# Rolling the middle 26 of 37 pipeline steps of a fused fast-weight attention and FFN kernel into a loop

### What is the reference?

```python
def step(W, kv):                       # scanned over 256 chunks of 16 tokens
    kc, vc = kv
    z = jnp.einsum('bhsd,bhde->bhse', kc, W)
    grad = jnp.einsum('bhsd,bhse->bhde', kc, (z - vc) * inv_n)
    return (W - LR * grad, z)
...
# k = rope(x @ Wk.T), v = x @ Wv.T; attn = layernorm(z) * ln_gamma + ln_beta, then @ Wo.T
x = _layernorm(x + attn(x))
g = jnp.einsum('th,ih->ti', x, gate_w) * gate_s      # gate_w, up_w: 1408 x 512
u = jnp.einsum('th,ih->ti', x, up_w) * up_s
out = jnp.einsum('ti,hi->th', silu(g) * u, down_w) * down_s
x = _layernorm(x + out)
```

### What does the change do?

`run`, which every engine calls to go through its ticks, writes out the ticks up to 3, then emits a hardware loop (`Fori`) over pair = 2 to 14 with two ticks in its body, 2*pair and 2*pair + 1 (ticks 4 to 29), and writes out ticks 30 to 35. In the loop the tile number is a register of the engine: each semaphore target and each DRAM row offset is `register * factor + constant`, while everything that depends on the parity of the tile (which buffer, which slot) stays a constant. The work of a tick and its order on each engine are the same. On TensorE the loop lies inside each arm of the `If`.

```diff
-        def run(tick, begin=-1):
-            for t in range(begin, NT + 4):
+        FIRST, LAST = 4, NT - 2
+
+        def run(eng, tick, begin=-1):
+            for t in range(begin, FIRST):
+                tick(Nth(t))
+            with eng.Fori(FIRST // 2, LAST // 2) as pair:
+                tick(Nth(0, pair))
+                tick(Nth(1, pair))
+            for t in range(LAST, NT + 4):
                 tick(Nth(t))
...
-            run(tick)                       # sync, gpsimd, scalar, vector
+            run(sp, tick)                   # and pool, act, dve
...
             with pe.If(inexact == 0):
-                run(lambda t: tick(t, F32R), 3)
+                run(pe, lambda t: tick(t, F32R), 3)
             with pe.Else():
-                run(lambda t: tick(t, F32), 3)
+                run(pe, lambda t: tick(t, F32), 3)
```

More of the change, by code:

```diff
@@ L416, in tick @@
                                                   bass.bass_isa.ReduceOp.max).then_inc(low_half_known, 1)
-            run(tick)
+            run(pool, tick)
         @block.scalar
@@ L532, in tick @@
                     act.wait_ge(small_in, 16 * 7)
-            run(tick)
+            run(act, tick)
         @block.tensor
@@ L925, in tick @@
                     dve.wait_ge(small_in, 16 * 7)
-            run(tick)
+            run(dve, tick)
 def rope_table():
```

### Where does the old version spend its time?

The page is one execution under the profiler, slowest core; times in us unless marked ns, Lnnn a source line. Parts: engine busy times, 40 slices in busy tenths (PEclk is TensorE's granted clock), DMA queues, the critical chain, the costliest instruction groups (busy, mean ns, idle before and its releaser), DMA issues.

```text
span 2052.7 us, 54706 instructions
## 1 busy us (share of the span) xinstructions
PE 1949.6 (95%) x22424; PEld 1550.6 (76%) x22424; DVE 1219.4 (59%) x2814; ACT 938.1 (46%) x2258; POOL 582.4 (28%) x651
## 2 busy tenths in 40 slices
PE   5669999999999999999999999999999999998887
PEld 3347877778787777878777787877778787777775
DVE  3484665666566566656656665665666566565532
ACT  2324444444444444445444444544444454444421
POOL 2012323223332322333232233323323332332332
PEclk9769999999999999999999999999999999999999
DMA  6842222222332222232222223222222322222110
GB/s 208 265 132 82 86 88 60 82 73 86 94 88 86 61 82 71 87 95 85 89 60 83 67 90 94 87 87 59 85 73 84 94 88 86 63 82 56 49 35 21
DMA packets 211019, 176.61 MB, mean 86 GB/s; under 512 B 34193, under 2 KB 165521, under 8 KB 210577
## 3 DMA queue, kind: packets, MB, share of 16 engines
q1 hardware_dynamic: 210768, 173.08, 28.2%
HBM read 105.86 MB, written 75.76 MB: 88 GB/s over the span
## 4 chain that ended last, share of the span: by engine, by line
PE 90%; DVE 5%; ACT 2%; issue 1%; SPq 1%; DMA 1%; POOL 0%; POOLq 0%; DVEq 0%
PE gu_acc L616 35%; PE work L597 28%; PE down_acc L628 14%; PE state_acc L587 5%; PE z_acc L570 4%; PE work L604 3%; PE gu_acc L604 1%; DVE err L799 1%; DVE fm L828 1%; ACT fm L475 1%; SPq L286 1%; DVE low_half L864 1%; DVE hid L806 1%; ACT hid L451 1%; DMA v_rows<-v_scr 0%
## 5 line engine op out<-in xcount | busy, mean ns | idle before, releaser
L799 DVE TENSOR_TENSOR err<-z_acc,v_rows 32x256 f32<-32x256 f32 x1024 | 430.0, 420 | 177.8 <-PE z_acc L570 148.9
L378 POOL TENSOR_TENSOR hid_lo<-hid,hid_hi 128x256 fp32r<-128x256 f32 x352 | 267.2, 759 | 912.0 <-ACT hid_hi L461 911.9
L427 ACT ACTIVATE state<-state_acc 32x256 f32<-32x256 f32 x1028 | 385.5, 375 | 87.9 <-PE state_acc L587 63.9
L616 PE MATMUL gu_acc<-x_hi,gw 128*128 128x256 f32 x1408 | 385.8, 307 | 8.6 <-DVE x_lo L843 3.6
L616 PE MATMUL gu_acc<-x_hi,uw 128*128 128x256 f32 x1408 | 349.7, 281 | 0.0
L616 PE MATMUL gu_acc<-x_lo,gw 128*128 128x256 f32 x1408 | 349.6, 281 | 0.0
L616 PE MATMUL gu_acc<-x_lo,uw 128*128 128x256 f32 x1408 | 349.3, 281 | 0.0
L806 DVE SCALAR_TENSOR_TENSOR hid<-gu_acc,up_scale,hid 128x256 f32<-128x256 f32 x352 | 170.2, 484 | 297.3 <-ACT hid L451 296.4
L440 ACT ACTIVATE v_rows<-z_acc 128x256 f32<-128x256 f32 x256 | 98.6, 385 | 521.3 <-DVE err L799 521.3
L616 PEld LDWEIGHTS gu_acc<-x_hi,gw 128*128 128x128 f32 x1408 | 266.0, 189 | 59.8 <-DVE hid L806 23.8
L628 PE MATMUL down_acc<-dw,hid_hi 128*128 128x512 f32 x704 | 284.2, 404 | 2.8 <-POOL hid_lo L378 2.8
(11 more groups left out here) (67 smaller groups left out, 2117.3 us busy)
## 6 DMA issues: line engine op xcount, KB each, us to landing
x_fm<-xT SPq DMA_DIRECT2D x64, 256.0 KB, 3.3
k_scr<-k_tok SPq DMA_DIRECT2D x32, 512.0 KB, 2.9
k_rows<-k_scr SPq DMA_DIRECT2D x512, 32.0 KB, 1.9
v_rows<-v_scr SPq DMA_DIRECT2D x512, 32.0 KB, 1.8
z_scr<-v_rows SPq DMA_DIRECT2D x512, 32.0 KB, 1.7
z_tok<-z_scr SPq DMA_DIRECT2D x32, 512.0 KB, 3.9
x_tok<-x SPq DMA_DIRECT2D x32, 512.0 KB, 3.5
out<-x_tok SPq DMA_DIRECT2D x32, 512.0 KB, 2.9
```

The source lines that it names most:

```text
L378: pool.tensor_tensor(hid_lo[m % RING][:], hid[m % 2][:], hid_hi[m % RING][:].bitcast(F32), ALU.subtract).then_inc(hid_lo_ready, 1)
L427: act.activation(state[q, :, e].rearrange("p (r g) e -> p r g e", r=2), state_acc[q, :, 0:P].rearrange("p r (g e) -> p r g e", e=HEAD), AC ...
L616: mm = pe.matmul(gu_acc[:, k * TOK:(k + 1) * TOK], lhsT=w[:, c, m * P:(m + 1) * P].bitcast(dt), rhs=part[:, c].bitcast(dt), start=(c == 0 ...
L799: dve.tensor_tensor(err[q, g:g + 2, :, :].rearrange("p a (r h) e -> p a r (h e)", r=2), z_acc[q, :, 0:P].rearrange("p r (a c) -> p a r c", ...
```

### How fast was the old version?

| | |
|---|---|
| median of 3 runs | 2059.11 us (2054.83 to 2060.22) |
| the profiled execution | 2054.83 us, span 2052.7 us |
| TensorE busy with matmuls | 1949.6 us, 95% |
| TensorE loading weights (overlaps) | 1550.6 us, 76% |
| VectorE | 1219.4 us, 59% |
| ScalarE | 938.1 us, 46% |
| GpSimd | 582.4 us, 28% |
| instructions in the trace | 54706, of them 22424 matmuls |
| mean granted TensorE clock | 0.977 of 2.4 GHz |
| DMA | 176.61 MB, mean 86 GB/s |
| chain that ended last | PE 90%, DVE 5%, ACT 2%, issue 1%, SP queue 1%, DMA 1% |
| instruction fetch queues | 180 and 71 packets, 2.95 and 0.57 MB |

### What was expected?

The prediction took TensorE to bound the looped ticks; 12 us for the jumps and 3 us for the first scan chunk and register waits made 15 us on 2059, so 2074 us, between 2056 and 2112.

### Did it help?

The kernel now needs 1.8% more time.

The kernel with the loop took 2094.31 us (median of 4 runs, 2091.09 to 2096.87) against 2058.27 us before: slower by 36.0 us, ratio 1.0176 with a 95% interval of 1.0154 to 1.0198.

A forecast was written before the change was run, and what follows sets the result against it.

The forecast's parts named there:

- The direction: Whole kernel: slower, with chance 0.63, against 0.32 for the same and 0.05 for faster.
- the bound: Looped ticks: TensorE's matmuls fill 61.81 of 62 us, so unhidden additions come on top of its time.
- the price of a jump: At each of 12 jumps back: 0.5 to 1.8 us exposed, 6 to 22 us in all, likeliest 12.
- the one branch in the trace before: The trace's only branch, with a register load before it, left TensorE idle for 1.84 us; taken as evidence of jump cost.
- 1.6 us of queued matmuls: At a tick's end: the last projection's work, which may stand queued and hide the jump behind it.
- The upward case: After a jump, a code fetch longer than 1.84 us would lead toward the upper end; no chance of its own.
- The arithmetic: First scan chunk behind a jump and waits on computed register values: perhaps 0.1 us a tick over 26 ticks, 3 us.
- The slack in the scan: Between a chunk's error operations and state matmuls: 1.0 us; delays beyond it by 0.2 us each would add 42 us.
- The case for no slowdown: Every sequencer runs far enough ahead to hide jump and arithmetic behind queued matmuls: 2059 us; chance of the same 0.32.

The follow-up runs named there:

- the tiny one: The kernel before, with a 3-pass TensorE loop around one long-fulfilled wait ahead of ticks 6, 8, ... 28: 2056.90 us, ratio 0.9998.

### Why was the prediction wrong?

**The direction and the bound were right.** The prediction said that TensorE bounds the looped ticks (61.81 of 62 us busy; a tick is a little shorter than that stretch, 59.85 us with 59.66 busy, which changes nothing in the argument), that nothing can be gained, and that what the loop adds comes on top. The kernel went from 2058.27 to 2094.31 us, ratio 1.0176 [1.0154, 1.0198], where 2074 us was forecast.

**The main cause.** TensorE's own 12 jumps back to the head of a loop whose code must be read in anew account for the 36.0 us: the trace has 22.9 us in 12 pauses of 1.7 to 2.3 us behind them, and 13.7 us because at 8 of the 12 the granted clock went from 2.4 down to 1.2 GHz for a few us afterwards. With TensorE's ticks written out and the loop kept on the other four engines the kernel took 2058.3 us, ratio 1.0008 [0.9998, 1.0017]. With near jumps at the same twelve places and no far ones it took 2056.9 us, ratio 0.9998 [0.9989, 1.0008]. That the reading of the code makes such a pause, and not the jump, is shown by moving the code alone: with 216 tiny instructions put in once at the start the looped kernel took 2143.5 us, because each of its 12 jumps then landed some 13 instructions (an estimate) ahead of the end of a 16 KB packet of code and was followed by two pauses, 60.0 us in all, the second of them with no jump ahead of it, only a new packet; and a loop over 14 ticks, which took 2099.2 us with two pauses behind each of its 6 jumps, took 2077.0 us with 64 instructions put in, and one pause.

**The step that failed: the price of a jump.** The prediction put 0.5 to 1.8 us on each jump, likeliest 1.0, 12 us in all. It measured 3.0 us. Three things were wrong with the term.

- It was taken from the one branch in the trace before, 1.84 us of idle time with a register load in it. No code was brought for that branch: TensorE's code queue has no packet from 148 to 164 us. It shows the price of reading a register and of a wait, not that of a far jump, which needs a packet that nothing has asked for ahead of time. A row that looks like the thing in question was used for it without asking whether its cause is there.
- It took 1.6 us of queued matmuls as enough to hide most of the jump. They hid what they could, but the latency is longer: the last wait ahead of the jump was fulfilled at 460.91 us, the queued matmuls ran until 463.32, and the first matmul of the loop's head came at 465.59, so up to 4.7 us go by and 2.3 of them show. The idea of hiding was right: with the jump moved from the start of the tick to behind its third slot (slot 2), where 16 gate/up, 3 projection and 4 down matmuls stand ahead of it, the pause fell to 1.1 us and the loss to 14.9 us.
- The clock was left out of the sum. A pause of some 2 us could cost 1.7 us more (13.7 / 8) in matmuls at half speed. Where the pauses were 0.9 to 1.35 us the clock stayed at 1.00 behind all twelve. It did not follow the length alone: behind pauses of 1.90 and 1.83 us it stayed, behind one of 1.66 it fell.

**The upward case was named.** That "a fetch of code after the jump longer than the 1.84 us" would add time stood in the prediction as a way to the upper end, without a price of its own. It should have been the main case: the trace before already had a queue of 180 packets of 16.4 KB that brings TensorE's code in step with its use. The Trainium skill names the mechanism, in "Runtime: NRT & Kernel Launch", section "Instruction fetch mechanics": code is refilled in blocks of 16 KiB or 256 instructions, in sequence, and a taken branch whose target lies outside the pages held must fetch the target before it can go on. This case agrees in three numbers: 16.4 KB a packet, no cost for near jumps (ratio 0.9998), and a second pause some 13 instructions in when the jump lands ahead of a block's end.

**The arithmetic was cheaper than its term.** The prediction gave 0.1 us a tick, 3 us, to the first scan chunk behind a jump and to register targets. The odd ticks of the loop have register targets too and start without a pause, and the four other engines' loops cost 1.6 us, not to be told from zero. The slack in the scan (1.0 us between the error operations and the state matmuls) was not used up: from 330 to 1780 us TensorE has no new wait for VectorE.

**The case for no slowdown** needed every sequencer to be far enough ahead of its jump. The jumps of VectorE, ScalarE, GpSimd and SyncE did cost nothing that can be measured, but the record shows another reason: they had no code to wait for. From 340 to 1780 us the queue that brings their code carried 52 packets before and none with the loop. Their bodies are short (on VectorE 175 instructions in two ticks), which is the likely reason; the length alone was not varied. TensorE's body of two ticks, some 2800 instructions, was brought anew on each pass, with 153 packets in that stretch against 134, and TensorE has no idle time to hide the wait.

**What stays open.** At the jump back at 465 us in the looped kernel the packet of code had gone over by 462.5 us, 3.1 us ahead of the first matmul behind it:

```profile
q8 instruction: 1, 0.02, 19.2%
```

(the code queue of the kernel after, from 462.0 to 462.5 us; it has no packet between 462.5 and 465.6). What goes on in those 3.1 us the trace doesn't show. The same time goes by where there is no jump: behind the second packet of the moved code some 3 us, too. It was not tried how long a loop body on TensorE may be and still stay held, so that it jumps for free as the tiny one did; and why the clock fell behind some of the pauses and not behind others of the same length is open.

### What carries over to other kernels?

On an engine that is busy all the time, a jump back to code that has to be brought anew has a price of its own, here 3.0 us with one packet of code to wait for and 7.1 us with two; look for it in the timeline as an "issue" wait at the head of the loop's body. It is least where the most matmuls stand queued ahead of the jump and its target does not lie just ahead of the end of a 256-instruction block, and it vanishes if only the bounding engine's code is written out and the others keep their loop (ratio 1.0008). Look at the code queues for which engines it concerns: one whose queue falls silent in the loop has no code to wait for. When looped variants are compared, remember that a few instructions added anywhere ahead of the loop can move it by 22 us down or 49 us up for a reason that has nothing to do with them; and a pause on TensorE is to be priced together with the clock that it may cost.

### What did the runs show of the hardware that was not expected?

- The place of the code matters as much as the number of jumps: 6 jumps took 2099.2 us and 12 took 2094.3; moved by 64 instructions the 6 took 2077.0, moved by 216 the 12 took 2143.5.
- A second pause within one group of matmuls that has no wait in it, 2.3 to 3.2 us long, always at the same matmul, is code that is not there yet: its packet goes over only as the code ahead of it starts to run (between 471.0 and 471.5 us, for matmuls at 471.02 and 474.26). The count of packets on the code queue tells the same (2 more for a jump with one pause, 3 for one with two).
- Pauses of 1.66 to 2.27 us were followed by a granted clock at the lower level in 8 cases of 12, pauses of 0.89 to 1.35 us in none of 12.
- A loop of two ticks on VectorE, ScalarE, GpSimd and SyncE, 175 instructions on VectorE and 140 on ScalarE, brings no code at all while it runs: 52 packets from 340 to 1780 us before, none with the loop.
